# Token rows written to the regions of their experts during attention, in an attention and mixture-of-experts layer on one core

## The chip, the cores and the metric

One core of a Trainium2 chip. The metric is device time in microseconds of one execution. A profiled execution gives the trace. PE is TensorE, DVE VectorE, ACT ScalarE, POOL GpSimd, SP SyncE, which only issues DMAs here.

## The reference

A block of pre-norm attention and a mixture of experts, each with its residual, on four sequences of 512 tokens of width 512 (2048 tokens), all in float32.

```
x = x + attention(layernorm(x))     # 16 heads of 32; rotary, layernorm of q and k,
                                    # causal (q.k)^4 / row sum, output projection
h = layernorm(x)
scores = sigmoid(h @ gate_weight.T)           # 16 experts in 4 groups
# two groups by the sum of their two best, then 4 experts in them
w = 2.5 * scores[chosen] / sum(scores[chosen])
y_e = (silu(h @ g_e.T) * (h @ u_e.T)) @ d_e.T # hidden width 256
x = x + sum_e w_e * y_e + shared(h)           # shared: one more such expert
```

## The kernel before, in words

**Attention** runs as four batches of one sequence, `sequence(b, before)` on each engine; three of them are one loop. A batch has 16 steps (4 groups of 4 heads, 4 blocks of keys). In a step PE makes scores, ACT and DVE raise them to the fourth power into `s_p4` (two buffers), POOL multiplies the diagonal block by the causal mask (L851, four a step, counted in `p4_masked`), and PE then makes the product with v and the row sums (L552), which free the buffer for the step after next. Batch b carries the routing of batch b-1 in its steps: DVE's group and expert choices (steps 1 to 6), `choice_places` (8, place of each choice within its expert, from PE's counts in `places`), `place_rows` (9 to 12, one-hot rows), then PE's `table` (15), which adds token numbers into a table of expert by place, `slot_tab`. SP meanwhile brings the experts in, ACT and DVE split them into two float16 parts, and SP stores them in `w_scratch`. At a batch's end the normalised rows (two float16 parts, packed) go to `xn_scratch`, in `vtok`'s place, and the routing weights beside them (`store_weights`, 16 of 32 columns).

**The mixture** runs over 96 tiles of 128 rows. Tiles 0 to 15 are the tokens in order, with the shared expert, and their result plus residual is stored to `out`; the last batch's routing (`routing(t)`) is done between them, up to t=10. Tiles 16 to 95 (TB=16, RT=80) are the routed ones: as many as needed for each expert in turn, the rest empty. `find_tiles` and `find_rows` make for each tile the expert's number (`expert_id`) and the row numbers (`row_id`); what is not used names spare rows behind the tokens.

A tile on PE is `gate_up` (three quarters), `hidden_T` of the tile before, the last quarter, `gather_T` of the next (transposes, L597), `down` of the tile before (L627). ACT copies the transposes and makes silu; DVE's `hidden` scales and splits, `output` scales the result into `yy[par]`. For routed tiles POOL writes the row numbers (`gidx`), gathers the rows by an indirect DMA (L879) into one of two `xg` buffers, picks the weight of the tile's expert by `weight` (L866), and later adds the result rows into `out` by an indirect DMA (L885) four tiles behind. Each scatter-add waits until all earlier ones have landed (`added`), because another expert may add to the same token; `yy` is also free only then. SP's `load_down` (L394) waits for `y_ps` of the tile two before, reads the expert's number and loads its down weights.

Engines work their own list in order. The order of the issues on POOL and SP is written out by hand. The line that orders the scatter-adds in `step` of POOL is:

```
                pool.wait_ge(y_sb, t.at(-3))
                pool.wait_ge(added, t.at(-4 - TB) * 16)
                scatter_numbers(t.plus(-3))
                scatter(t.plus(-4))
```

Of the kernel before, what the change touches and what calls it, by code (L numbers as in the profile page):

```python
# [50 lines left out]
WC = 32  # L51
XW = E + WC
# [6 lines left out]
JB = T // P  # L59
NCOL = NX * JB  # L60
CH = NCOL // P
# [3 lines left out]
class Tile:  # L65


    def __init__(self, r, lo):
        self.r, self.lo, self.par = r, lo, lo % 2

    def at(self, d=0):

        return self.lo + d if self.r is None else self.r * 2 + (self.lo + d)
# [4 lines left out]
    def uses(self, d=0):  # L78

        return self.lo // 2 + 1 + d if self.r is None else self.r + (self.lo // 2 + 1 + d)  # L80
# [11 lines left out]
def tile_pairs(eng, lo, hi, step):  # L92

    with eng.Fori(0, (hi - lo) // 2) as r:
        step(Tile(r, lo))
        step(Tile(r, lo + 1))


def constants():
# [18 lines left out]
    col = np.arange(NCOL).reshape(CH, P).T  # L118
    c["col_piece"] = col % JB
    c["col_onehot"] = (col // JB)[:, :, None] == e[None, None, :]  # L120
    c["col_id"] = np.repeat((col // JB + 1)[:, :, None], P, 2)
    c["token"] = np.arange(1, T + 1).reshape(TB, P).T
    c["free_row"] = (T + 1 + np.arange(P))[:, None]
# [3 lines left out]
def build(nc, x, w_qkv, w_out, ln_scale, ln_bias, gate_w, expert_bias, w_experts, cst, out):  # L127
    ctx = ExitStack()
    with ctx:
# [5 lines left out]
        xn_dram = nc.dram_tensor("xn_scratch", [T + P, XW], I32, kind="Internal").ap()  # L135
# [6 lines left out]
        EARLY = 5  # L142
# [30 lines left out]

        wrow = sb("wrow", [P, MB, WC])
        slot_tab = sb("slot_tab", [P, CH, P])
        seen = sb("seen", [P, MB + 1, NX])
        row_id = sb("row_id", [P, RT], I32)
        expert_id = sb("expert_id", [P, RT], I32)
        oh4 = sb("oh4", [P, MB * TOPK * NX])
        tmp4 = sb("tmp4", [P, MB])  # L180
        tile_hot = sb("tile_hot", [P, CH, RT])
        d16, d16i, d2 = sb("d16", [P, 2, NX]), sb("d16i", [P, 2, NX], I32), sb("d2", [P, 3, CH])
        free = sb("free", [P, RT])
# [5 lines left out]
        qkn = sa("qkn", [P, 2 * E])  # L189
        s_p4 = sa("s_p4", [P, 2, HG, N])  # L190
# [6 lines left out]
        ra = sa("ra", [P, MB * TOPK, P], F16)  # L197
        rb = sa("rb", [P, MB * TOPK, NCOL], F16)
        cmp = rb[:].rearrange("p i n -> p (i n)").bitcast(F32)
# [8 lines left out]
        xn16 = vtok[:].rearrange("p m e -> p (m e)").bitcast(F16).rearrange("p (m h e) -> p m h e", m=MB, h=2)  # L208
# [68 lines left out]

        FIRST = 11  # L280
        def all_tiles(eng, step, routing):
            for t in range(FIRST):
                step(Tile(None, t))
# [1127 lines left out]
```

## Time and profile before

| | us |
|---|---|
| median of 3 runs | 1276.63 (1271.21 to 1283.46) |
| profiled execution | 1274.74 |
| its span, first to last instruction | 1273.0 |
| granted clock of TensorE, mean | 0.883 |

How to read the rows below: a timeline row has the start and the duration in us, the engine, the source line, the operation and its tiles (output<-input), and in brackets the idle time of the engine before it with what ended that. SPq is SP's queue, where a row is the issue of a DMA. A row of a source line gives shortest, median and longest in ns and the first and last start; "DMA to landing" is from the issue to the landing. A wait row gives who waited for what: total us, times, longest. A row of a DMA queue gives packets, MB, and the time that its packets took as a share of 16 engines.

### The profile page before, as it was taken

Reading aid. Unit: us, or ns where it says so; the run is one execution under the profiler, and the core shown is the slowest. Engines: PE = TensorE matmul, PEld = TensorE weight load, DVE = VectorE, ACT = ScalarE, POOL = GpSimd, SP = SyncE. Lnnn points to the kernel's source line nnn. Section 1 sums busy time; section 2 is a strip of 40 time slices with the busy share of each in tenths; the row PEclk is TensorE's granted clock in tenths of the full one; section 3 lists DMA queues with packets and bytes.
Section 4 is the critical chain, followed back from the end, with each engine's and each line's share of the span. In section 5 each row is a group of like instructions: output and inputs, shape, how many; then the busy total and the mean of one; then the engine's idle time right before and its main releaser. Section 6 shows DMA issues by size and latency. Waiting matters only on the chain. (4 is left out here: it accounts for less than half of the span.)

```text
span 1273.0 us, 21652 instructions
## 1 busy us (share of the span) xinstructions
PE 1011.8 (79%) x5786; PEld 478.0 (38%) x5787; DVE 804.6 (63%) x1709; ACT 516.6 (41%) x950; POOL 433.8 (34%) x670
## 2 busy tenths in 40 slices
PE   5957798676997669876687879888888888878883
PEld 2422245122443214442235445444444334434441
DVE  2867687788695895858865866544455445445552
ACT  2376434655246452345634324333333323333331
POOL 0035300444003450004520001555555555555552
PEclk9977898678996679967887889899999989999996
DMA  8015430224501337202445787777887777777884
GB/s 324 1 50 171 168 140 1 100 101 150 185 0 50 133 116 290 108 1 99 149 151 186 246 323 246 174 184 177 190 185 188 187 159 185 180 176 183 190 182 83
DMA packets 76791, 194.43 MB, mean 153 GB/s; under 512 B 9920, under 2 KB 11072, under 8 KB 75328
## 3 DMA queue, kind: packets, MB, share of 16 engines
q1 hardware_dynamic: 58816, 150.58, 34.4%
q0 software_dynamic: 17920, 43.26, 18.8%
q8 instruction: 17, 0.28, 0.1%
q14 instruction: 38, 0.31, 0.1%
HBM read 132.72 MB, written 61.10 MB: 152 GB/s over the span
## 5 line engine op out<-in xcount | busy, mean ns | idle before, releaser
L851 POOL TENSOR_TENSOR s_p<-s_p,c_causal 128x128 f32<-128x128 f32 x256 | 171.2, 695 | 482.0 <-DVE s_p L1188 478.0
L606 PE MATMUL bank<-arena,xgT 128*128 (+1 forms) x1152 | 285.9, 386 | 3.7 <-ACT xgT L815 3.1
L552 PE MATMUL bank<-s_p,vtok 128*32 128x128 f32 (+3 forms) x512 | 121.9, 603 | 96.0 <-DVE arena L1138 55.6
L462 PE MATMUL bank<-arena 128*128 128x512 f32 x384 | 172.1, 607 | 5.4 <-DVE arena L1158 3.4
L808 ACT ACTIVATE hT<-bank 128x512 f16<-128x512 f16 x96 | 57.3, 597 | 275.7 <-PE bank L616 275.7
L606 PEld LDWEIGHTS bank<-arena,xgT 128*128 128x128 f16 x1152 | 108.8, 99 | 131.9 <-issue 42.5
L627 PE MATMUL bank<-wd,hT 128*128 128x512 f16 x576 | 149.2, 398 | 0.7 <-ACT hT L808 0.7
L885 POOL DMA_INDIRECT out<-yy,sidx x80 | 128.7, 1609 | 46.0 <-issue 45.0
L1367 DVE TENSOR_SCALAR yy<-bank,hsc 128x512 f32<-128x512 f32 x80 | 60.0, 750 | 129.6 <-DMA out<-yy,sidx 114.2
L768 ACT ACTIVATE arena<-bank 128x512 f32<-128x512 f32 (+3 forms) x256 | 97.9, 436 | 98.6 <-PE bank L538 71.6
L815 ACT ACTIVATE xgT<-bank 128x1024 f16<-128x1024 f16 x96 | 98.2, 1023 | 84.3 <-PE bank L597 81.1
L597 PE MATMUL bank<-ident,xg 128*128 128x128 f16 x768 | 62.2, 227 | 68.2 <-DMA xg<-xn_scratch,gidx 68.1
L462 PEld LDWEIGHTS bank<-arena 128*128 128x128 f32 x384 | 73.6, 195 | 95.9 <-issue 95.8
L1188 DVE TENSOR_TENSOR s_p<-arena 128x512 f32<-128x512 f32 (+3 forms) x128 | 64.1, 527 | 61.5 <-ACT arena L768 57.9
L879 POOL DMA_INDIRECT xg<-xn_scratch,gidx x80 | 85.9, 1073 | 40.4 <-issue 38.9
L1327 DVE TENSOR_TENSOR hh<-sg,bank 128x256 f32<-128x256 f32 x96 | 40.4, 420 | 77.1 <-ACT sg L824 76.3
L597 PEld LDWEIGHTS bank<-ident,xg 128*128 128x128 f16 x768 | 48.1, 101 | 106.8 <-DMA xg<-xn_scratch,gidx 99.7
L552 PEld LDWEIGHTS bank<-s_p,vtok 128*32 128x32 f32 x512 | 27.4, 122 | 158.4 <-POOL s_p L851 89.9
L552 PE MATMUL bank<-s_p,ones 128*32 128x128 f32 (+3 forms) x512 | 83.8, 576 | 0.0
L1131 DVE SCALAR_TENSOR_TENSOR arena<-arena 128x768 f16<-128x768 f32 x68 | 77.9, 1146 | 0.0
L538 PE MATMUL bank<-arena 32*128 32x512 f16 (+3 forms) x768 | 59.9, 366 | 21.7 <-DVE arena L1144 11.0
L627 PEld LDWEIGHTS bank<-wd,hT 128*128 128x128 f16 x576 | 54.4, 102 | 51.6 <-issue 8.3
(154 smaller groups left out, 1362.9 us busy)
## 6 DMA issues: line engine op xcount, KB each, us to landing
wd<-w_scratch SPq DMA_DIRECT2D x82, 512.0 KB, 4.2
arena<-w_experts SPq DMA_DIRECT2D x34, 768.0 KB, 5.9
w_scratch<-arena SPq DMA_DIRECT2D x34, 768.0 KB, 4.5
arena<-w_scratch SPq DMA_DIRECT2D x17, 1024.0 KB, 8.1
xin<-x SPq DMA_DIRECT2D x5, 1024.0 KB, 9.2
arena<-x SPq DMA_DIRECT2D x4, 1024.0 KB, 6.6
x_scratch<-arena SPq DMA_DIRECT2D x4, 1024.0 KB, 4.4
xn_scratch<-vtok SPq DMA_DIRECT2D x4, 1024.0 KB, 5.1
```

The source lines that it names most:

```text
L462: mm = pe.matmul(bank[w][:], xnT[:, c, m * P:m * P + P], wqkv[:, c, w * E:w * E + E], start=(c == 0), stop=(c == EC - 1))
L552: mm = pe.matmul(bank[6 + n][r, P * kb:N], w, s_p4[:, (i - 1) % 2, j, 0:N - P * kb], start=(kb == 0), stop=(kb == MB - 1), skip_group_chec ...
L597: mm = pe.transpose(oct16(bank[k])[:, c], xg[:, k, 0:E].bitcast(F16)[:, c * P:c * P + P], ident16[:])
L606: mm = pe.matmul(bank[2 + k][:], xgT[:, k, xh * EC + c, :], w, start=(c == 0 and xh + wh == 0), stop=(c == EC - 1 and xh == 1))
L627: mm = pe.matmul(bank[5 + k][:], hT[:, k, hh_ * FC + c, :], wd[:, k, wh, c, :], start=(c == 0 and hh_ + wh == 0), stop=(c == FC - 1 and hh ...
L768: act.activation(s_sq[:, j, 0:N - P * kb], bank[j][:, 0:N - P * kb], ACT.Square, scale=1.0 / (QS * QS)).then_inc(sq_done, 1)
L815: act.activation(xgT[:, k], oct16(bank[k]), ACT.Copy).then_inc(gT_sb, 1)
L851: pool.tensor_tensor(d, d, C["causal"][:], ALU.mult).then_inc(p4_masked, 1)
L879: pool.indirect_dma_start(out=xg[:, k], out_offset=None, in_=xn_dram, in_offset=bass.IndirectOffsetOnAxis(ap=gidx[:, k:k + 1], axis=0)).th ...
L885: pool.indirect_dma_start(out=out, out_offset=bass.IndirectOffsetOnAxis(ap=sidx[:, k:k + 1], axis=0), in_=yy[:, k], in_offset=None, comput ...
L1131: dve.scalar_tensor_tensor(out=halves[:, j, 1, a], in0=stage[:, j, a], scalar=WS, in1=halves[:, j, 0, a], op0=ALU.mult, op1=ALU.subtract). ...
L1188: dve.tensor_tensor(s_p4[:, i % 2, j, 0:N - P * kb], s2, s2, ALU.mult).then_inc(p4_done[0], 1)
```

## The change

The place of a token's row in the list of its expert is now also its address. Each expert has a region of T+128 rows in a new DRAM tensor `xs_scratch`, and behind them is one more of spare rows. A row is 514 words: the packed normalised row, the token's number, its weight for that expert. In attention, after the masks of steps 9 to 12, POOL writes the rows of the batch before into the regions by plain indirect DMAs, four a step (one for each 128 tokens, round k for the k-th choice), and before each round rewrites the weight column of `xrow`, for which the round before must have landed. The last batch's sixteen are issued during the shared tiles, and behind them sixteen more that fill 128 rows behind each expert's last. The one-hot rows, PE's table and its products, `find_rows`, the gather, `wr` and `store_weights` go. `find_tiles` finds for each tile the expert, the row offset, and the count of scatter-adds of the other parity that it must wait for. SP loads a routed tile as 128 rows in one piece, four buffers. A scatter-add waits for the one two before, and for the one just before only where the expert changes or the tile is empty. `EARLY`, the experts loaded before the last batch, is 4 and not 5.

```diff
+XW = E + 2
+CAPR = T + P
+XROWS = NX * CAPR + NX * P
...
-        EARLY = 5
+        EARLY = 4
...
             def load_rows(t):
-                k = t.par
-                if not t.below(2):
-                    sp.wait_ge(gT_ps, t.at(-1))
-                sp.dma_start(xg[:, k, 0:E], xn_dram[bass.ds(t.at() * P, P), 0:E]).then_inc(rows_in[k], 16)
+                q = t.quarter
+                if not t.below(4) and t.below(TB + 4):
+                    sp.wait_ge(gT_ps, t.at(-3))
...
+                at = sp.value_load(row_off[0:1, bass.ds(t.at(-TB), 1)], min_val=0, max_val=XROWS - P)
+                if t.below(TB + 4):
+                    sp.wait_ge(h_ready, t.at(-3))
+                else:
+                    sp.wait_ge(numbers, t.at(-1 - TB))
+                sp.dma_start(xg[:, q].bitcast(I32), xs_dram[bass.ds(at, P), :]).then_inc(rows_in[q], 16)
...
+                if b == 0:
+                    sp.wait_ge(spare_ready, 1)
+                    for j in range(NX):
+                        at = NX * CAPR + j * P
+                        sp.dma_start(xs_dram[at:at + P, :], spare[:].bitcast(I32)).then_inc(spare_out, 16)
...
+            def routed_step(t):
+                if not t.is_(NT - 2) and not t.is_(NT - 1):
+                    load_rows(t.plus(2))
+                load_down(t)
+
             sp.wait_ge(ids_ready, 1)
+            sp.wait_ge(spare_out, 16 * NX)
+            sp.wait_ge(scattered, 16 * (B * MB * TOPK + NX))
+            load_rows(Tile(None, TB))
+            load_rows(Tile(None, TB + 1))
...
             def sequence(b, before):
                 for m in range(MB):
                     act.wait_ge(qkv_ps, b * (3 * MB) + (3 * m + 3))
-                    if m == 0 and before is not None:
-                        act.wait_ge(xn2_out, b * 16)
...
+            def row_weights(b, k):
+                if k == 0:
+                    pool.wait_ge(places_ready, b + 1)
+                else:
+                    pool.wait_ge(scattered, b * (ROUND * TOPK) + k * ROUND)
+                pool.tensor_tensor(xrow[:, :, E + 1], w4[:, :, k], ones[:, 0:MB], ALU.mult).then_inc(tails, 1)
+
+            def place_rows(k):
+                for m in range(MB):
+                    pool.indirect_dma_start(out=xs_dram, out_offset=bass.IndirectOffsetOnAxis(
+                        ap=place_id[:, m, k:k + 1], axis=0), in_=xrow[:, m].bitcast(I32), in_offset=None).then_inc(scattered, 16)
+
+            def sequence(b, before):
                 for i in range(NG * MB):
+                    k = i - 9
+                    if before is not None and 0 <= k < TOPK:
+                        row_weights(before, k)
                     for j in range(HG):
                         pool.wait_ge(p4_done[j % 2], b * (NG * MB * 2) + (2 * i + j // 2 + 1))
...
                         pool.tensor_tensor(d, d, C["causal"][:], ALU.mult).then_inc(p4_masked, 1)
+                    if before is not None and 0 <= k < TOPK:
+                        place_rows(k)
...
+            for k in range(TOPK):
+                row_weights(B - 1, k)
+                pool.wait_ge(tails, (B - 1) * TOPK + (k + 1))
+                place_rows(k)
+            pool.wait_ge(ids_ready, 1)
+            for e in range(NX):
+                pool.indirect_dma_start(out=xs_dram, out_offset=bass.IndirectOffsetOnAxis(ap=spare_idx[:, e:e + 1], axis=0),
+                                        in_=spare[:].bitcast(I32), in_offset=None).then_inc(scattered, 16)
+            def row_numbers(t):
+                q = t.quarter
+                pool.tensor_tensor(sidx[:, q:q + 1], xg[:, q, E:E + 1].bitcast(I32), zero[:], ALU.add).then_inc(numbers, 1)
...
+            def step(t):
+                k, n = t.par, t.plus(-TB)
...
+                pool.wait_ge(numbers, n.at(1))
                 if not t.below(TB + 2):
+                    pool.wait_ge(added[k], n.uses(-1) * 16)
+                if not t.is_(TB):
+                    pool.wait_ge(added[1 - k], others)
+                if not t.is_(NT - 2) and not t.is_(NT - 1):
+                    pool.wait_ge(rows_in[t.plus(2).quarter], t.plus(2).rounds() * 16)
+                pool.wait_ge(y_sb, t.at(1))
+                row_numbers(t.plus(2))
+                scatter(t)
...
             def find_tiles():
...
+                per_tile = cmp[:, 0:RT * NX].rearrange("p (t e) -> p t e", t=RT)
+                dve.tensor_tensor(per_tile, end.unsqueeze(1).to_broadcast([P, RT, NX]),
+                                  C["iota"][:, 0:RT].unsqueeze(2).to_broadcast([P, RT, NX]), ALU.is_le)
...
+                dve.tensor_reduce(past, per_tile, AX_X, ALU.add)
...
+                dve.tensor_tensor(per_tile, per_tile, nt.unsqueeze(1).to_broadcast([P, RT, NX]), ALU.mult)
...
+                dve.tensor_reduce(rows, per_tile, AX_X, ALU.add)
+                dve.tensor_tensor(same[:, 1:RT], past[:, 1:RT], past[:, 0:RT - 1], ALU.is_equal)
...
+                dve.scalar_tensor_tensor(out=same[:, 1:RT], in0=same[:, 1:RT], scalar=-16.0, in1=C["others"][:, 1:RT],
+                                         op0=ALU.mult, op1=ALU.add)
...
+                dve.tensor_copy(others_in[:, 1:RT], same[:, 1:RT])
```

## Rows read from the trace of the kernel before

**Rows 1.** The page: busy time of engines; the software queue

```profile
PE 1011.8 (79%) x5786; PEld 478.0 (38%) x5787; DVE 804.6 (63%) x1709; ACT 516.6 (41%) x950; POOL 433.8 (34%) x670
...
q0 software_dynamic: 17920, 43.26, 18.8%
```

**Rows 2.** Waits from 785 us on: total us, times, longest

```profile
DVE yy L1367 <- DMA out<-yy,sidx: 114.2, 67, 4.9
PEld bank L597 <- DMA xg<-xn_scratch,gidx: 99.7, 66, 4.4
```

**Rows 3.** Timeline of routed tiles: start us, us, instruction, idle before it

```profile
1001.48 1.46 PE L627 MATMUL bank<-wd,hT 128*128 128x512 f16 x6
...
1004.09 0.55 SPq L394 DMA_DIRECT2D wd<-w_scratch  x1
...
1006.04 1.60 POOL L885 DMA_INDIRECT out<-yy,sidx  x1 [0.54 <-issue]
...
1010.98 0.18 POOL L875 COPY sidx<-row_id 128x1 int32 x1 [1.01 <-DMA out<-yy,sidx]
...
1012.55 0.62 PE L597 MATMUL bank<-ident,xg 128*128 128x128 f16 x8 [0.82 <-DMA xg<-xn_scratch,gidx]
```

**Rows 4.** Timeline of PE and DVE, first routed tiles

```profile
785.65 2.11 PE L606 MATMUL bank<-arena,xgT 128*128 x9
...
788.92 1.46 PE L627 MATMUL bank<-wd,hT 128*128 128x512 f16 x6
790.36 2.11 PE L606 MATMUL bank<-arena,xgT 128*128 x9
...
791.51 0.75 DVE L1358 SCALAR_TENSOR_TENSOR yy<-bank,hsc,x1r 128x512 f32<-128x512 f32 x1
...
816.21 1.04 PE L597 MATMUL bank<-ident,xg 128*128 128x128 f16 x8 [3.40 <-DMA xg<-xn_scratch,gidx]
```

**Rows 5.** Timeline of PE, the last tile's gate and up

```profile
1245.18 2.11 PE L606 MATMUL bank<-arena,xgT 128*128 x9
```

**Rows 6.** Source lines L885 (scatter-add) and L879 (gather), with landing

```profile
L885 POOL DMA_INDIRECT out<-yy,sidx x80: 1571/1605/1811, 800.7 to 1265.1; - x80
...
DMA to landing us min/median/max: 4.4/4.9/6.7
...
L879 POOL DMA_INDIRECT xg<-xn_scratch,gidx x80: 972/1074/1225, 776.4 to 1239.2; - x80
...
DMA to landing us min/median/max: 3.2/3.7/6.0
```

**Rows 7.** Timeline of POOL, masks of attention: last batch, then first batch

```profile
621.55 2.71 POOL L851 TENSOR_TENSOR s_p<-s_p,c_causal 128x128 f32<-128x128 f32 x4 [6.47 <-DVE s_p L1188]
...
634.78 2.94 POOL L851 TENSOR_TENSOR s_p<-s_p,c_causal 128x128 f32<-128x128 f32 x4 [1.87 <-DVE s_p L1188]
645.64 5.39 POOL L851 TENSOR_TENSOR s_p<-s_p,c_causal 128x128 f32<-128x128 f32 x8 [7.91 <-DVE s_p L1188]
...
117.38 2.65 POOL L851 TENSOR_TENSOR s_p<-s_p,c_causal 128x128 f32<-128x128 f32 x4 [3.86 <-DVE s_p L1188]
...
129.09 2.16 POOL L851 TENSOR_TENSOR s_p<-s_p,c_causal 128x128 f32<-128x128 f32 x3 [0.24 <-ACT s_p L760]
```

**Rows 8.** Timeline of DVE and PE in the shared tiles

```profile
703.54 1.22 DVE L995 TENSOR_TENSOR rb<-rb,c_tie 128x1024 f32<-128x1024 f32 x1
...
726.94 0.42 DVE L1327 TENSOR_TENSOR hh<-sg,bank 128x256 f32<-128x256 f32 x1
...
742.35 3.60 PE L498 MATMUL bank<-ra,rb 128*128 128x128 f16 x32 [5.03 <-DVE rb L1103]
```

**Rows 9.** DMA queues, 735 to 776 us

```profile
q1 hardware_dynamic: 5549, 13.11, 89.3%
```

**Rows 10.** DMA issues, whole span: count, KB each, median landing

```profile
wd<-w_scratch SPq DMA_DIRECT2D x82, 512.0 KB, 4.2
...
xg<-xn_scratch SPq DMA_DIRECT2D x16, 256.0 KB, 4.0
```

More of the change, by code:

```diff
@@ L89, in shared, with tile_fours @@
         return self.lo < TB
[L92 to L96, printed above, removed]
+def tile_fours(eng, lo, hi, step):
+    with eng.Fori(0, (hi - lo) // 4) as r:
+        for k in range(4):
+            step(Tile(r, lo + k))
 def constants():
@@ L398, in shared_step @@
             def shared_step(t):
-                if t.r is not None or t.lo < TB - 2:
+                if t.below(TB - 2):
                     load_rows(t.plus(2))
@@ L589, in gather_T @@
                 k = t.par
[L590 to L593 removed]
+                pe.wait_ge(rows_in[t.quarter], t.rounds() * 16)
                 if not t.below(2):
@@ L785, in sequence @@
                 copy_first(b + 1, 3)
+                if before is not None:
+                    act.wait_ge(xn2_out, b * 16)
+                    act.wait_ge(scattered, b * (16 * MB * TOPK))
                 for m in range(MB):
@@ L883, in scatter @@
-            def scatter(t):
-                k = t.par
-                pool.indirect_dma_start(out=out, out_offset=bass.IndirectOffsetOnAxis(ap=sidx[:, k:k + 1], axis=0),
-                                        in_=yy[:, k], in_offset=None, compute_op=ALU.add).then_inc(added, 16)
-            def weight_and_rows(t):
-                weight(t.plus(-2))
-                pool.wait_ge(weights_here, t.at(-1 - TB))
-                pool.wait_ge(numbers, t.at(-1 - TB) * 2 if not t.below(TB + 4) else t.at(2 - TB))
-                if t.is_(NT - 1):
-                    gather_numbers(t.plus(-1), again=True)
-                else:
-                    gather_numbers(t.plus(1))
-                gather(t)
@@ L926, in _ @@
             pool.wait_ge(zeros_out, 16)
[L927 to L948 removed]
+            for t in range(TB, TB + 2):
+                pool.wait_ge(rows_in[t % 4], Tile(None, t).rounds() * 16)
+                row_numbers(Tile(None, t))
+            for t in range(TB, TB + 4):
+                step(Tile(None, t))
+            tile_fours(pool, TB + 4, NT - 4, step)
+            for t in range(NT - 4, NT):
+                step(Tile(None, t))
+            for k in range(2):
+                pool.wait_ge(added[k], 16 * RT // 2)
         @block.vector
@@ L1266, in find_tiles @@
                 dve.drain()
[L1267 to L1272 removed]
+                dve.tensor_tensor(end, base, nt, ALU.add)
@@ L1297, in routing @@
+                dve.drain()
+                dve.scalar_tensor_tensor(out=rows, in0=past, scalar=float(CAPR), in1=rows, op0=ALU.mult, op1=ALU.add)
+                dve.drain()
+                dve.tensor_scalar(past, past, 1.0, float(NX), ALU.add, ALU.min)
+                dve.tensor_copy(row_off[:], rows)
+                dve.drain()
+                dve.tensor_copy(expert_id[:], past).then_inc(ids_ready, 1)
             def routing(t):
```

310 lines of the change are left out of this document (93 added, 217 removed).

## The prediction

> **What bounds the kernel now.** I read the page first. PE is busy for 79% of the span and the software DMA queue, through which POOL's gathers and scatter-adds go, holds 18.8% of the 16 engines [rows 1]: neither figure names a limit, so the stages have to be read one by one. The list of waits, cut to the time after 785 us, shows two DMA waits at the top: VectorE before its routed output (114.2 us, 67 times, for the scatter-add that still reads the output buffer) and TensorE before the transposes of the gathered rows (99.7 us, 66 times) [rows 2].
>
> The timeline of one routed tile shows why. A scatter-add starts at 1006.04; what waits for its landing starts at 1010.98, 4.94 us later; a copy of 0.18 and a gap of about 0.5 follow before the next scatter-add. Each may start only when the one before has landed, so the ring is 4.94 + 0.2 + 0.5 = 5.7 us per tile. Between two of them POOL must also fit the gather, so that PE sits idle until the rows come (0.82 us at 1012.55) [rows 3]. What PE could do alone is seen where neither transfer binds yet: the gate-up groups of the first routed tiles start at 785.65 and 790.36, 4.71 us apart, and after an idle stretch of 3.40 us the same eight transposes take 1.04 us, at the lower clock, where 0.62 is usual [rows 3, 4]. From 785.65 to the last tile's gate-up at 1245.18 there are 79 intervals of 459.5/79 = 5.82 us [rows 4, 5]. So the routed stage is bound by the chain of scatter-adds, about 1.1 us a tile above PE's pace. From 1245.18 to the end of the span at 1273.0 it is 27.8 us more.
>
> **The change, part by part.** *Row writes in attention (batches 1 to 3).* The four groups of four indirect writes are on POOL, between the causal masks of steps 9 to 12, and before the masks of steps 10, 11 and 12 POOL now waits until the previous group has landed (the weight column of xrow is about to be rewritten). Behind that wait stand the masks, for them PE's value product, for that the s_p4 buffer of ACT and DVE two steps on: nothing can get past by more than a step. No plain indirect write is in the trace. Its issue is bounded by the gather (1.07 us, with a gap of 0.16 taken: 1.2) and the scatter-add (1.6 us and a gap of 0.5: 2.1), its landing by their medians, 3.7 and 4.9 [rows 6]. It has the direction of the one and the plain copy of the other, so I take the middle, 1.6 and 4.4. A cycle is then: masks 2.6 (the groups of four take 2.6 to 2.9 [rows 7]), three issues 4.8, landing of the last 4.4, waking POOL and writing the weight column 0.5: 12.3 us. Ends: 2.6 + 3.6 + 3.7 + 0.4 = 10.3 and 2.6 + 6.3 + 4.9 + 0.7 = 14.5.
> Before, the masks of step 9 end at 624.26 and those of step 12 at 637.72, so three cycles took 13.5 us; the masks of step 13 start 7.9 us later [rows 7]. After, three cycles take 36.9 (+23.4) and step 13 starts after four issues, 6.4 (-1.5). DVE's one-hot rows and PE's table product go (2.0 us of PE late in the batch) and the arithmetic before step 9 gets about 0.7 shorter: -2.7. That is +19.2 a batch, **+58 for three** (ends +35 and +83; the other batches repeat these times). The freed DVE time can't be cashed in, because POOL is now late first: the first batch, which has no routing work in it, goes from step 9 to step 12 in 11.2 us (120.03 to 131.25) [rows 7], so even with free writes the gain is only about 6 us a batch, 18 in all, the bound below nothing.
> A page of the Trainium skill speaks to the landing: "DMA: Bandwidth & Descriptors", section "Anatomy of one DMA", gives a software DMA about 2.0 us plus its bytes over 436 GB/s, by which 263 KB would land in an estimated 2.6 us. The scatter-adds of this trace need 4.9 and the gathers 3.7 [rows 6], so the trace doesn't agree. By the rule three landings a batch would be 1.8 shorter each and this term some +42.
>
> *Shared tiles and the start of the routed ones.* Before, the first routed gate-up is at 785.65. DVE: the table product and its wait go (PE waited 5.03 us for DVE at 742.35 and then took 3.60 [rows 8]), as do 2.7 us around the two later products. find_tiles grows: four passes over 128x1280 elements at 1.22 us per 1024 [rows 8] are 6.2 with drains, and some fifteen small operations make it about 10.5, all between tile 4 and tile 5. Hidden(5) moves from 726.94 [rows 8] to about 736; with 4.6 us a tile from there, the routed stage could start at 783, 3 us earlier. POOL: the last batch's writes start when the places are known, near 722. Three rounds of 4.8 + 4.4 + 0.5 = 9.7 make 751; four more rows and the sixteen fillers, twenty issues of 1.6, end at 783; the last lands at 786; SP's load 0.1 + 4.0 [rows 10] and 1.8 from the transposes to the next gate-up give 792. DMA: the sixteen engines are 89% busy with SP's queue alone here [rows 9], some 50 us of the 61 to 783, plus 2.9 for the expert that is no longer loaded early; the software queue held 18.8% of 1273 us for 160 transfers, 1.5 us each [rows 1], so 32 more are 48. If they simply add, 101 us of transfers from 722 end at 823. I take 810, about the middle of 792 and 823: **+24** (ends -3 and +37). The sixteen fillers of the first batch are issued beside other work on SP and cost nothing on the path; were there no cover they would be 16 x 1.5 = 24 us. ACT's copy of v no longer waits for the store of the normalised rows: PE has other products there, so nothing.
>
> *The routed loop.* The gather is replaced by a load on SP issued two tiles ahead, and a scatter-add waits only for the one two before while the expert is the same. The stall that goes is replaced by a longer ring of the row and down-weight loads. SP now issues the rows of tile u+4 only after POOL's row_numbers, which follow y of tile u, and the down weights of u+2 stand behind that on SP's queue. The last shared output was written at 792.26, 6.6 us after the gate-up of the next tile [rows 4]; then row_numbers 0.4, the row load's issue and the reading of the expert's number 1.6 (before, the number and the wake alone took 1002.94 to 1004.09, 1.15, and an issue 0.55 [rows 3]), landing 4.7 (4.2 is the median [rows 10], and rows and scatter-add now start together with it): 13.3 from a gate-up to the down product two tiles on, which is due 3.3 after its own gate-up (785.65 to 788.92 [rows 4]). So 2T = 10.0, **5.0 us a tile**; bounds 4.7 (PE) and 5.6 (if the landing is 5.9). Counted from the reference on its own inputs, 73 of the 80 tiles hold tokens, of 15 experts, and 7 are fillers: 14 changes of expert and 7 fillers stay in series, at the old ring of 5.7. 58 x 5.0 + 21 x 5.7 = 410 against 459.5, -50. At the end only one or two scatter-adds are outstanding and not four: output after 9.5, scatter 0.9, lag 2, and 7.9 for the last one and the end as before, 20.3 for 27.8, -7.5. **-57** (ends -75 and -22).
>
> Sum: +58 + 24 - 57 = +25. The profiled execution took 1274.7 us (span 1273.0), so 1299 to 1300; it is 1.9 below the median of the three times shown, 1276.6, and I give 1299.
>
> **The rivals.** *Faster: the row writes are cheap.* Place: POOL between the masks of steps 9 and 13. Price: at the gather's own figures a cycle is 10.3 us and attention loses 35; if the DMA engines overlap the two queues, the routed start is POOL's 792 (+6), and the routed loop runs at PE's 4.7 (-75): 1274.7 - 34 = 1241. The point of decision is a cycle of about 10 us with the other terms as I have them: then attention costs 33 and all cancels. For it speaks the gather's 1.07 and 3.7 [rows 6]; against it that the writes go to HBM like the scatter-add and that attention has its own expert traffic. *No difference.* Attention at +40, start at +12, routed at -57: 1270. *Slower still, the change doesn't do what it says.* Two overlapped scatter-adds share the sixteen engines with the loads and each lands so much later that a pair takes twice the old ring: routed keeps 5.8 and only the end gains, -10 in all: 1274.7 + 58 + 24 - 10 = 1347. Against it: at 1.5 us of engine time a scatter-add leaves room inside 5 us.
>
> **How the numbers follow.** Forecast 0.53 (its own range 1275 to 1330), cheap writes 0.20, no difference 0.17, serial all the same 0.10. The terms' ends taken together reach 1232 and 1373; all at one end is unlikely, so the range is 1246 to 1342. About 1% is what a measurement of this kernel can tell from no change. Faster by over 1% takes the first rival and the edge of the others: 0.22; slower by over 1% most of the forecast and the last rival, 0.58; within it 0.20.
>
> **What would show it.** Right: in the attention of batches 1 to 3 the masks wait for DMA on xs_scratch three times a batch, with step 9 to 12 in 30 us or more and not 13.5; PE's idle time before the value product grows there; the first routed gate-up comes some 20 us later than the end of the shared tiles allows; routed tiles are 5.0 apart and DVE's wait of 114.2 us for the scatter is nearly gone. Wrong: a mask-to-mask cycle under 10 us, a routed start before 795 (less attention's growth), or routed tiles still 5.7 apart within one expert.

## The result, and the profile after

The kernel after takes 1299.88 us (median of 10 runs, 1296.79 to 1307.65) against 1274.18 for the kernel before beside it: ratio 1.0205, 95% interval 1.0174 to 1.0236. That is 2% slower. The profiled execution has a span of 1296.2 us, 23.2 longer than before. The page:

```profile
PE 996.2 (77%) x5650; PEld 476.4 (37%) x5651; DVE 763.9 (59%) x1574; ACT 516.8 (40%) x950; POOL 385.2 (30%) x525
...
q0 software_dynamic: 17920, 42.04, 17.1%
```

TensorE, VectorE and GpSimd got less to do than in [rows 1], ScalarE the same, and the time rose. A table by stage says where. Each border is a PE row: the first gate-up with shared weights, the first with routed ones, the last one. The first row here is the kernel before's; its other two are in [rows 4, 5].

```profile
689.42 1.03 PE L606 MATMUL bank<-arena,xgT 128*128 128x512 f16 x2 [1.94 <-ACT xgT L815]
...
721.05 1.03 PE L602 MATMUL bank<-arena,xgT 128*128 128x512 f16 x2 [1.94 <-ACT xgT L801]
...
843.82 3.21 PE L602 MATMUL bank<-arena,xgT 128*128 x9
...
1269.93 2.11 PE L602 MATMUL bank<-arena,xgT 128*128 x9
```

| us | before | after | difference | predicted |
|---|---|---|---|---|
| attention (to the first shared gate-up) | 689.4 | 721.05 | +31.6 | +58 |
| shared tiles (to the first routed one) | 96.2 | 122.8 | +26.6 | +24 |
| routed tiles (79 intervals) | 459.5, 5.82 each | 426.1, 5.39 each | -33.4 | -50 |
| end | 27.8 | 26.3 | -1.5 | -7.5 |
| span | 1273.0 | 1296.2 | +23.2 | +25 |

So the total is right and two of its terms are not: attention was overstated by 26 us, the routed gain with the end by 23, and the errors cancel. The batches of attention, by the starts of their output projections, grew by 13.0, 9.7 and 8.7 us.

**Attention.** POOL's timeline in the last batch:

```profile
637.81 2.65 POOL L857 TENSOR_TENSOR s_p<-s_p,c_causal 128x128 f32<-128x128 f32 x4
640.63 1.00 POOL L843 DMA_INDIRECT xs_scratch<-xrow,place_id  x1 [0.16 <-issue]
...
644.96 0.96 POOL L843 DMA_INDIRECT xs_scratch<-xrow,place_id  x1 [0.30 <-issue]
651.76 0.20 POOL L838 TENSOR_TENSOR xrow<-w,ones 128x4 f32<-128x4 f32 x1 [5.85 <-DMA xs_scratch<-xrow,place_id]
651.91 1.68 POOL L857 TENSOR_TENSOR s_p<-s_p,c_causal 128x128 f32<-128x128 f32 x4
...
657.60 0.96 POOL L843 DMA_INDIRECT xs_scratch<-xrow,place_id  x1 [0.30 <-issue]
660.72 0.20 POOL L838 TENSOR_TENSOR xrow<-w,ones 128x4 f32<-128x4 f32 x1 [2.16 <-DMA xs_scratch<-xrow,place_id]
...
670.12 3.15 POOL L857 TENSOR_TENSOR s_p<-s_p,c_causal 128x128 f32<-128x128 f32 x4
```

A write is issued in 0.96 us with a gap of 0.30. In steps 10 and 11 POOL comes late, finds all four masks' inputs there and takes 1.68 us for them, not 2.65; in step 12 it takes 3.15. The landing is seen twice: 6.8 us from the issue at 644.96, while a store and a load of experts were on SP's queue, and 3.1 from the one at 657.60, when that queue moved nothing. From the end of the masks of step 9 (640.5) to those of step 12 (673.3) it is 32.8 us, and 32.5 and 31.1 in the two batches before; 36.9 were predicted, and it was 13.5 in the kernel before [rows 7]. The waits of the whole execution:

```profile
POOL xrow L838 <- DMA xs_scratch<-xrow,place_id: 46.7, 12, 7.1
...
PE bank L553 <- POOL s_p L857: 96.4, 47, 9.9
```

Twelve waits are three in each of four batches: 30.8 us of the 46.7 in attention, 15.9 among the shared tiles. PE's wait for POOL's masks was 40.0 us in 44 times in the kernel before.

**The shared tiles.** PE was busy 83.1 us there before and 85.9 after, at granted clocks of 0.91 and 0.85: what grew is above all idle time, from 13.2 to 36.9. PE's timeline has three holes where before it never waited for a load, all for a load of SP:

```profile
809.24 1.03 PE L593 MATMUL bank<-ident,xg 128*128 128x128 f16 x8 [10.73 <-DMA xg<-xn_scratch]
...
821.93 1.03 PE L593 MATMUL bank<-ident,xg 128*128 128x128 f16 x8 [5.25 <-DMA xg<-xn_scratch]
...
841.48 0.62 PE L593 MATMUL bank<-ident,xg 128*128 128x128 f16 x8 [3.95 <-DMA xg<-xs_scratch]
```

PE also waits for DVE, whose `find_tiles` (757.96 to 769.34, 11.4 us) now stands between two tiles; the longest of these waits is 9.6 us:

```profile
PE bank L612 <- DVE h L1284: 15.4, 4, 9.6
```

That wait is made up again. The gate-up of tile 11 before and after:

```profile
762.73 2.11 PE L606 MATMUL bank<-arena,xgT 128*128 128x512 f16 x9
...
795.53 2.11 PE L602 MATMUL bank<-arena,xgT 128*128 128x512 f16 x9
```

Counted from the first shared gate-up these are 73.3 and 74.5 us: the kernel before stood still for DVE and its table product at 742.35 [rows 8], where the one after runs on. From here to the first routed gate-up it is 22.9 us before and 48.3 after, and 25.4 of the 26.6 us lie there: PE is idle for 21.2 us (the three holes and 1.25 for DVE) and busy for 27.1 instead of 23.0, at a granted clock of 0.81 and not 1.00.

Why the rows come late stands in SP's timeline. The two issues at 785.32 store expert halves, and the next issue on SP comes when they have landed, 15.3 us after SP was through with them:

```profile
785.32 1.37 SPq L324 DMA_DIRECT2D w_scratch<-arena  x2
802.01 0.33 SPq L338 DMA_DIRECT2D xg<-xn_scratch  x1
```

L336, behind the stores, waits for them to land, since the experts' weights are read back from there, and the rows and residuals of the shared tiles stand behind it (DVE waited 24.5 us for residuals). The kernel before has the same wait in the same place:

```profile
SPq L343 <- DMA w_scratch<-arena: 10.1, 1, 10.1
```

It cost PE nothing there. After, it is 5 us longer, and the loads behind it are slower: the rows of shared tiles land in 7.2 us at the median, where it was 4.0 [rows 10]. The 16 DMA engines are 91% busy from 753.6 to 843.8.

**The routed tiles.** Two tiles, where the down product has to wait:

```profile
988.33 0.18 POOL L876 TENSOR_TENSOR sidx<-xg,zero 128x1 int32<-128x1 int32 x1 [3.75 <-DVE yy L1304]
988.66 1.56 POOL L880 DMA_INDIRECT out<-yy,sidx  x1 [0.16 <-issue]
988.68 0.35 SPq L345 DMA_DIRECT2D xg<-xs_scratch  x1
...
989.95 0.56 SPq L398 DMA_DIRECT2D wd<-w_scratch  x1
...
995.33 0.55 SPq L398 DMA_DIRECT2D wd<-w_scratch  x1
...
1000.36 1.47 PE L623 MATMUL bank<-wd,hT 128*128 128x512 f16 x6 [0.39 <-DMA wd<-w_scratch]
```

The two waits of [rows 2] are nearly gone, as the change says (DVE waits for a scatter-add once, 3.8 us). In their place stands the chain that the prediction named: row number, row load, and 1.27 us behind it the down weights, which land 5 us after their issue, at the product that needs them. On the page of the kernel before, the group of that product had 0.7 us of idle time before it; now:

```profile
L623 PE MATMUL bank<-wd,hT 128*128 128x512 f16 x576 | 147.1, 394 | 43.4 <-DMA wd<-w_scratch 22.3
```

### The profile page after: what moved, and what is told of

Read it like the earlier page. It is cut to its first block and busy times, and to the rows that moved or that the text cites. A ratio compares the mean times of both kernels' runs of the same rounds, so it can differ in the third digit from the quotient of the medians.

```text
span 1296.2 us, 20849 instructions
## 1 busy us (share of the span) xinstructions
PE 996.2 (77%) x5650; PEld 476.4 (37%) x5651; DVE 763.9 (59%) x1574; ACT 516.8 (40%) x950; POOL 385.2 (30%) x525
## 5 line engine op out<-in xcount | busy, mean ns | idle before, releaser
L857 POOL TENSOR_TENSOR s_p<-s_p,c_causal 128x128 f32<-128x128 f32 x256 | 160.3, 652 | 414.8 <-DVE s_p L1132 410.7
L553 PE MATMUL bank<-s_p,vtok 128*32 128x128 f32 (+3 forms) x512 | 126.3, 627 | 135.0 <-POOL s_p L857 96.4
L623 PE MATMUL bank<-wd,hT 128*128 128x512 f16 x576 | 147.1, 394 | 43.4 <-DMA wd<-w_scratch 22.3
L880 POOL DMA_INDIRECT out<-yy,sidx x80 | 125.2, 1565 | 19.8 <-issue 19.8
L876 POOL TENSOR_TENSOR sidx<-xg,zero 128x1 int32<-128x1 int32 x82 | 15.0, 184 | 316.2 <-DMA out<-yy,sidx 157.3
L623 PEld LDWEIGHTS bank<-wd,hT 128*128 128x128 f16 x576 | 51.6, 100 | 100.7 <-issue 40.4
L553 PE MATMUL bank<-s_p,ones 128*32 128x128 f32 (+3 forms) x512 | 88.5, 581 | 0.0
L593 PEld LDWEIGHTS bank<-ident,xg 128*128 128x128 f16 x768 | 52.8, 101 | 44.1 <-DMA xg<-xn_scratch 17.0
```

The costliest lines, as they stand in the source:

```text
L553: mm = pe.matmul(bank[6 + n][r, P * kb:N], w, s_p4[:, (i - 1) % 2, j, 0:N - P * kb], start=(kb == 0), stop=(kb == MB - 1), skip_group_chec ...
L593: mm = pe.transpose(oct16(bank[k])[:, c], xg[:, t.quarter, 0:E].bitcast(F16)[:, c * P:c * P + P], ident16[:])
L623: mm = pe.matmul(bank[5 + k][:], hT[:, k, hh_ * FC + c, :], wd[:, k, wh, c, :], start=(c == 0 and hh_ + wh == 0), stop=(c == FC - 1 and hh ...
L857: pool.tensor_tensor(d, d, C["causal"][:], ALU.mult).then_inc(p4_masked, 1)
L880: pool.indirect_dma_start(out=out, out_offset=bass.IndirectOffsetOnAxis(ap=sidx[:, q:q + 1], axis=0), in_=yy[:, k], in_offset=None, comput ...
```

## The experiments

They ran on three chips, and each ratio is to the kernel before on the same chip: 1263.64 us for one weight, rounds apart, halves earlier and down weights ahead; 1264.85 for no writes in attention, no writes of the last batch, no waits across and all in series; 1273.14 for the last three. The kernel after ran beside none of them. Stages are read from one profile each. Kernels whose attention is that of after reached the shared tiles at 719.7 to 724.9, and those whose shared stage is that of after took 121.3 to 127.2 us for it, so a few us of a stage mean nothing.

### What in the writes costs attention

**One weight for all rounds**: the column is written once, so no round waits for a landing. It holds the first choice's weight for all four.

```diff
-                if k == 0:
-                    pool.wait_ge(places_ready, b + 1)
-                else:
-                    pool.wait_ge(scattered, b * (ROUND * TOPK) + k * ROUND)
+                if k:
+                    return
+                pool.wait_ge(places_ready, b + 1)
...
```

> The weight column is written once a batch, not four times (all four rounds of a batch carry the first choice's weight), so POOL no longer waits for a round to land; the sixteen issues stay where they are. Theory A, the landings between the rounds are what attention pays for: in the changed kernel POOL waited 46.7 us for them, 30.8 of it in the three batches, and of the 31.6 us that the first shared tile came later (721.05 for 689.42) 20 to 28 go; time about 1275. Rival, the sixteen issues themselves (1.27 us apart, 20 us a batch) hold the masks up: the first tile stays at 715 or later and the time falls by 5 us at most.

Measured: 1269.81, ratio 1.0049 (1.0027 to 1.0073). The first shared gate-up is at 691.5; in the kernel after it is at 721.05, and in the two kernels with its attention on the same chip at 724.8 and 724.9. So the landings cost some 30 to 33 us, a little more than the 20 to 28 expected. The shared stage stays at 121.3.

**The rounds two steps apart**, in steps 9, 11, 13 and 15.

```diff
-                    k = i - 9
+                    k = {9: 0, 11: 1, 13: 2, 15: 3}.get(i, -1)
```

> The rounds are issued after steps 9, 11, 13 and 15 instead of 9 to 12; nothing else differs, and the result is the same. A round has a whole step to land. Theory A: the waits of POOL for a landing in attention fall from 30.8 us to under 5 and the first shared tile comes 20 to 28 us earlier, near 697; time about 1276. Rival, the issues hold the masks up: little changes, first tile 715 or later. If it comes out earlier than the kernel that writes the weight once, then clustering of the issues costs too.

Measured: 1290.18, ratio 1.0203 (1.0143 to 1.0262), where the kernel after has 1.0205. Attention ends at 705.75, 15 to 19 us earlier, but the shared stage (126.4) and the routed one (433.4) took longer, and the ratio shows no gain. POOL's waits in attention, after first and then this one (us, times, longest):

```profile
POOL xrow L838 <- DMA xs_scratch<-xrow,place_id: 30.8, 9, 6.1
```

```profile
POOL xrow L838 <- DMA xs_scratch<-xrow,place_id: 30.8, 9, 4.7
```

The waits did not shrink; under 5 us were expected. POOL is late itself: the masks that were to cover the landing are already due when it comes to them, so they take 1.7 us (at 636.69) and the next wait begins. Distance in steps is little distance in time for an engine that is behind. Why attention is still 15 us shorter with the same total of waits isn't taken apart; in the last batch some masks behind a wait take 2.9 us again (at 642.73), so that part of the waiting lies where POOL would have had to wait for its inputs too.

**No writes in attention.** The rows of batches 0 to 2 aren't written and the routed tiles take spare rows and fixed row numbers, with the same traffic.

```diff
-                    if before is not None and 0 <= k < TOPK:
+                    if False:
                         place_rows(k)
...
```

> The row writes of the first three batches are left out altogether, with their waits; routed tiles load the spare rows and scatter to fixed rows 0 to 511. The last batch's writes and the fillers stay. It bounds what attention pays for the writes: by both theories the first shared tile comes at about 672, since the first batch, which has no routing, goes from step 9 to 12 in 11.2 us where the kernel before took 13.5, and the one-hot rows and PE's table are gone (6 us a batch under the kernel before's 689.4). If it stays near 689, the removed DVE and PE work was worth nothing.

Measured: 1246.64, ratio 0.9849 (0.9804 to 0.9893). The first shared gate-up is at 665.56, 54 to 56 us before the 719.7 to 721.4 of the three kernels with after's attention on the same chip. So the writes cost 55 us in three batches, of which 30 to 33 are the landings and the remaining 22 to 25 the issues with what hangs on them; and taking the one-hot rows and the table product out, without anything in their place, gains 24 us on the kernel before (689.4), 8 a batch. About 672 was expected. That 55 less 24 gives the +31.6 of the table is so by construction and shows nothing more.

### What holds the shared tiles

**The last expert halves stored earlier**, after shared tile 5.

```diff
-            for n in range(NH - 2, NH):
-                store_half(n)
+                if t == 5:
+                    for n in range(NH - 2, NH):
+                        store_half(n)
```

> The stores of the last expert's two halves are issued after shared tile 5 and not after tile 9; nothing else differs. In the changed kernel SP waits for them to land from 786.7 to 802.0, and behind that wait stand the rows and residuals of the next shared tiles (PE idle 10.73 and 5.25 us, DVE 15.2). Theory B, the shared stage is long because of that wait in SP's order: 12 to 16 us go, time about 1286, and the stretch from the first shared to the first routed gate-up falls from 122.8 to about 108. Rival, the DMA engines are simply full with 32 more transfers: the stall moves to the next load, under 4 us are won.

Measured: 1297.59, ratio 1.0262 (1.0189 to 1.0335); the shared stage takes 119.4 for 122.8, which is at the edge of what equal kernels show (121.3 to 127.2). The 12 to 16 us expected did not come. SP's long wait is gone from its list, and the loads have become slower instead. Issues from 700 to 850 us, KB each and the median time to landing, after and then this one:

```profile
arena<-w_scratch SPq DMA_DIRECT2D x13, 1024.0 KB, 8.4
...
xg<-xn_scratch SPq DMA_DIRECT2D x16, 256.0 KB, 7.2
```

```profile
arena<-w_scratch SPq DMA_DIRECT2D x13, 1024.0 KB, 10.2
...
xg<-xn_scratch SPq DMA_DIRECT2D x16, 256.0 KB, 8.4
```

**No writes of the last batch, no fillers**: the 32 indirect writes behind attention are left out, and the routed tiles take spare rows and fixed row numbers.

```diff
-            for k in range(TOPK):
-                row_weights(B - 1, k)
-                pool.wait_ge(tails, (B - 1) * TOPK + (k + 1))
-                place_rows(k)
...
```

> The last batch's sixteen row writes and the sixteen fillers are left out, those of the first three batches stay; routed tiles load the spare rows and scatter to fixed rows. Theory B, these 32 transfers make SP's wait for the last expert's stores long: first shared to first routed gate-up falls from 122.8 to 96 to 100 us, near the 96.2 of the kernel before. Rival, the stretch is long because of find_tiles on DVE and the order of SP's loads: it stays over 110.

Measured: 1284.15, ratio 1.0156 (1.0109 to 1.0204); the stage takes 109.7, 13 less. PE's waits in it:

```profile
PE bank L613 <- DVE h L1280: 16.4, 5, 9.5
PE bank L594 <- DMA xg<-xs_scratch: 5.0, 1, 5.0
PE bank L594 <- DMA xg<-xn_scratch: 3.8, 2, 3.3
```

PE's wait for shared rows fell from 16.0 to 3.8 us, though SP still waits 12.1 for its stores. So the 32 writes cost 13 us or somewhat more, by what they add to the DMA engines' work: their queue held 27.6% of the 16 engines for the 90 us from 753.6 to 843.8, 25 us in all.

```profile
q0 software_dynamic: 2560, 8.42, 27.6%
```

The 13.5 us that stay are not `find_tiles`: DVE's 9.5 at one place is there, but the gate-up of tile 11 is 72.9 us behind the first, as in the kernel before. They lie behind it: the first routed rows, which SP only asks for at the seam (5.0), the 3.8 for shared rows, 2.6 in three short waits for DVE, and 2.5 of slower products at a granted clock of 0.93 for 1.00.

### What holds the routed tiles

**Down weights ahead of the rows** on SP.

```diff
             def routed_step(t):
+                load_down(t)
                 if not t.is_(NT - 2) and not t.is_(NT - 1):
                     load_rows(t.plus(2))
-                load_down(t)
```

> In each routed step SP loads the down weights of tile t before it waits to load the rows of tile t+2; nothing else differs. Theory C, the down weights are late because they stand behind the rows and their wait for POOL's row numbers: the 43.4 us that PE is idle before the down product fall under 10, the routed interval falls from 5.39 to about 5.0 us (30 us in all), time about 1270. Rival, the scatter-adds that wait in series at changes of expert set the pace by way of the row numbers: the rows become late instead, PE waits before the transposes, and less than 8 us are won.

Measured: 1260.47, ratio 0.9973 (0.9942 to 1.0004), the same as the kernel before. The routed stage takes 382.6, 4.84 a tile, 43.5 less than after; 30 were expected. The same group of the page, and what PE now waits for there:

```profile
L623 PE MATMUL bank<-wd,hT 128*128 128x512 f16 x576 | 147.0, 394 | 0.7 <-ACT hT L794 0.7
...
PE bank L593 <- DMA xg<-xs_scratch: 11.6, 11, 2.0
```

All 43.4 us of idle time before the down product were the order of two issues. The changes of expert and the fillers, still in series here, can cost PE 12 us at most: it is busy for 370.6 of the 382.6, and nearly all the rest is this wait for rows. The rows are issued two tiles ahead and land in 3.6 us at the median.

**No waits across the parities**: a scatter-add never waits for the one just before; the row numbers are fixed ones, so the result leaves out where the rows belong.

```diff
-                if not t.is_(TB):
-                    pool.wait_ge(added[1 - k], others)
...
```

> Scatter-adds wait only for the one two before, never for the one just before; they go to fixed rows 0 to 511, four tiles in turn, so that neighbours never meet. The result leaves out where the rows belong. It bounds what the series at changes of expert and in the empty tiles costs: I expect 21 x 0.7 = 15 us less, routed interval about 5.2 and the tail 3 us shorter, time about 1282. If 30 us or more go, the series and not the loads on SP is what the routed stage still waits for.

Measured: 1280.67, ratio 1.0101 (1.0048 to 1.0154). The routed stage takes 416.1 (10 less), the end 19.4 (7 less). The 21 places in series therefore cost 17 us, 10 of them in the stage, and 5.27 us a tile stay without them: most of what the stage lacks is not theirs.

**All scatter-adds in series**, every tile taken as a change of expert.

```diff
-                dve.scalar_tensor_tensor(out=same[:, 1:RT], in0=same[:, 1:RT], scalar=-16.0, in1=C["others"][:, 1:RT],
+                dve.scalar_tensor_tensor(out=same[:, 1:RT], in0=same[:, 1:RT], scalar=0.0, in1=C["others"][:, 1:RT],
```

> The change's overlap alone is undone: every scatter-add waits for the one before (the 16 that is taken off the count within an expert is 0). If the overlap is what the routed stage gains by, the interval goes from 5.39 back to 5.8 or more (the old ring of 5.7, and 33 us are lost); time about 1330. Rival, the gain came from the rows loaded ahead by SP: it stays near 5.4 and the time within 5 us of the changed kernel.

Measured: 1388.1, ratio 1.097 (1.0913 to 1.1028); 6.51 a tile, where 5.8 or a little more was expected. The overlap is worth 88 us in this order of issues, and without it the kernel would be far behind the old one's 5.82.

**In series, with the down weights first**: the same scalar, and the two lines swapped as above.

> Down weights first, and every scatter-add in series. With the changed kernel's order, series cost 88 us (6.51 us an interval for 5.39), more than the old ring of 5.7 explains. Theory D: that is because the wait for the scatter-add before also holds up the row numbers, behind them SP's row load and behind that the down weights, so that a tile's ring holds both. With the down weights taken out of it, the interval falls to the scatter-add ring, 5.7 to 5.9, and the time is about that of the kernel before plus 20 (1290). Rival: serial scatter-adds are slow by themselves beside the loads, and it stays over 6.3.

Measured: 1377.54, ratio 1.0813 (1.0756 to 1.0869); 6.31 a tile. POOL's timeline:

```profile
1101.69 0.18 POOL L876 TENSOR_TENSOR sidx<-xg,zero 128x1 int32<-128x1 int32 x1 [4.52 <-DMA out<-yy,sidx]
1102.34 1.56 POOL L880 DMA_INDIRECT out<-yy,sidx  x1 [0.47 <-issue]
1107.64 0.18 POOL L876 TENSOR_TENSOR sidx<-xg,zero 128x1 int32<-128x1 int32 x1 [3.74 <-DMA out<-yy,sidx]
...
1114.12 0.18 POOL L876 TENSOR_TENSOR sidx<-xg,zero 128x1 int32<-128x1 int32 x1 [4.27 <-DMA out<-yy,sidx]
```

The ring (from one scatter-add to the next) is 5.95 and 6.48 here. The theory that down weights alone made it long falls: swapping them gave 0.2 a tile, and the interval did not come down to 5.7 to 5.9. The landing is 5.5 at the median, where it was 4.9 [rows 6]. What makes it longer isn't settled.

### Putting it together

**The weights in the row.** The row gets four weights and four expert numbers more, and DVE picks the weight of the tile's expert in `hidden`. No column is rewritten, so no round waits: one write a step in steps 9 to 15, nine behind them, the last batch's sixteen in a row. The down weights go first.

```diff
-XW = E + 2
+XW = E + 9
...
+                    if before is not None and i >= 9:
+                        place_row(i - 9)
+                if before is not None:
+                    for n in range(NG * MB - 9, MB * TOPK):
+                        place_row(n)
...
+                    dve.scalar_tensor_tensor(out=wsel[:, k, 0:4], in0=xg[:, t.quarter, E + 5:E + 9],
+                                             scalar=ended[:, 0, bass.ds(t.at(-TB), 1)], in1=xg[:, t.quarter, E + 1:E + 5],
+                                             op0=ALU.is_equal, op1=ALU.mult)
```

> A full version for the same result. A row carries all four weights and expert numbers of its token, DVE picks the weight of the tile's expert (two small operations more a tile), so no column is rewritten and no round waits for a landing; the writes are issued one after each of steps 9 to 15 and nine after step 15, where POOL has no masks; and SP loads the down weights first, as in the run that did that alone. From the parts: attention gets back the landings (29.5 us by the run with one weight) and most of the issues (26 us between that run and the one without writes), so the first shared tile comes near 670; the routed stage takes 383 to 390 us; the shared stage 118 to 122. Sum: span about 1210, ratio to the kernel before 0.95 to 0.96. If the issues cost wherever they stand, the first tile is at 690 and the ratio 0.97; if the two DVE operations are on the path, the routed interval is 5.0 or more instead of 4.84.

Measured: 1198.68, ratio 0.9423 (0.9387 to 0.9459): 5.8% faster than the kernel before, and a little better than the 0.95 to 0.96 expected.

```profile
602.28 2.65 POOL L845 TENSOR_TENSOR s_p<-s_p,c_causal 128x128 f32<-128x128 f32 x4 [5.29 <-DVE s_p L1123]
605.10 1.00 POOL L834 DMA_INDIRECT xs_scratch<-xrow,place_id  x1 [0.16 <-issue]
606.12 2.24 POOL L845 TENSOR_TENSOR s_p<-s_p,c_causal 128x128 f32<-128x128 f32 x4
...
643.13 0.96 POOL L834 DMA_INDIRECT xs_scratch<-xrow,place_id  x1 [0.30 <-issue]
```

POOL again waits for DVE before the masks of step 9, so it is ahead there, and a write behind each step's masks costs attention nothing: the first shared gate-up is at 664.86, where the kernel without any writes in attention has 665.56. The run changes two things in attention at once, the rewritten column and the place of the issues; their shares aren't separated beyond the runs above. The routed tiles take 381.0, 4.82 each, with PE busy for 371 us; the shared stage still takes 119.5. It is what remains.

**And the first routed rows asked for earlier**, in the last two rounds of SP's loop over the shared tiles.

```diff
+                if t >= TB - 1:
+                    load_rows(Tile(None, t + 1))
```

> The version before this, and SP issues the rows of the first two routed tiles two shared steps earlier, ahead of the stores of the last shared results. PE waited 3.95 us for them at the seam in the changed kernel (4.98 without the last writes, so it is SP's order and not the DMAs); these 4 us should go, ratio lower by 0.003. If the wait for all row writes is then met late, nothing changes or the stores behind it are late and it gets slower by a few us.

Measured: 1193.17, ratio 0.9368 (0.9332 to 0.9403). The shared stage takes 116.3, 3.2 less, and PE waits 1.5 us at the seam and not 5.6; the profiled spans of the two are the same (1193.5 and 1193.7), and the intervals of their ratios overlap, so the further 5 us of the median are not shown.

## Why the prediction was right, and where it was not

The forecast was 1299 and slower by over 1%; the time is 1299.9. That agreement is better than its reasons: by the table its terms were off by -26.4, +2.6, +16.6 and +6.0 us, which add to about -1, and that they do is luck.

**The cycle of the row writes** was right in its mechanism (masks, issues, a landing, the column, three times a batch) and mis-sized in two of its terms. The nine cycles take 10.7 us on average, not 12.3, and 14 of the 26 us by which attention was overstated are these. Issues are 1.27 apart, not 1.6: 1.0 us of a cycle. The masks take 2.0 on average (1.68 in six of the nine steps), not 2.6: 2.6 was read from rows in which POOL waits for each mask's input, and a late POOL mostly finds all four ready. The landing was well sized: 4.4 on average of the nine that POOL waited for, between 2.8 and 7.0.

The section "Anatomy of one DMA" of the Trainium skill's "DMA: Bandwidth & Descriptors", cited in the prediction, makes it an estimated 2.6 us for such a write. The shortest of the 64 landings was 2.7 and the median 3.4, so the trace agrees with it for the quickest writes, and not for those beside traffic on SP's queue (6.8 at 644.96).

**The rest of the miss in attention**, 12 us, lies outside these cycles. Steps 0 to 9 got 1.2 us a batch shorter and not 0.7. Steps 12 to 15 took 12.4 to 14.1 us where they took 18.1; 3.5 was taken off for them and 4.0 to 5.7 went. And from step 15 to the next batch the prediction took nothing off, while 6.6 us went in all, 5.4 of them at one place: between batches 2 and 3 PE of the kernel before waited 3.44 us for DVE (at 513.56), and after it did not. Whether that comes of the change no run shows. The step "only about 6 us a batch" with free writes was too low in total (24 us, 8 a batch), and 6.3 of the 24 are at that same place. The prediction was right that this gain is for the most part not to be had beside the waits: 3.8 us a batch of it lie in steps 9 to 12, where POOL is now late.

**The start of the routed tiles** came out as sized (+26.6 for +24) on another path; this is luck. The 24 was the middle of two ends, and neither decided. POOL's last filler is issued at 811.19, near the 783 of the sum once attention's 31.6 is added, and no tile waited for it: the routed rows were waited for 3.95 us, which is SP's own late request. The transfers don't simply add to 101 us either: 48 was put down for the 32 writes, by the price of gathers and scatter-adds, and their queue held the engines for 25. What happened is PE waiting for shared rows (16.0) and the first routed rows (4.0), and slower products after these holes (4.2). The 10.5 us for `find_tiles` took 11.4, and the prediction had it right that it does not delay the routed tiles. That SP's wait for its stores, 10.1 us in the kernel before and harmless there, would become the place where the shared rows run late was not in the prediction at all. Taking it away alone gives 3 us at most, since the loads then get slower; leaving out the 32 writes gives 13.

**The routed tiles** failed in one term. "2T = 10.0" used a landing of 4.7 for the down weights; the median is 5.3, and the same sum then gives 13.9 - 3.3 = 10.6, 5.3 us a tile. The run without waits across the parities measured 5.27, and 79 times 0.27 is 21 us. The other step, "14 changes of expert and 7 fillers stay in series, at the old ring of 5.7", was put at 21 x 0.7 = 15 us and cost 10 in the stage, by the same run. Its picture was too simple all the same: the row number waits for the landing, the row load for the number and the down weights for the row load, so a late scatter-add also delays PE's weights, and POOL waited 42 times for a landing before a row number, not 21:

```profile
POOL sidx L876 <- DMA out<-yy,sidx: 157.3, 42, 5.6
```

In series all through, a tile costs 6.3 to 6.5, not 5.7. What the prediction did not see is that the ring of 5.0 or 5.4 was a matter of the order of two issues: with the down weights first it is 4.84, near PE's pace.

**The end** gave 1.5 and not 7.5. The sum of 20.3 us had no fillers in series in it; without them the end is 19.4, and they cost 7:

```profile
1268.10 0.18 POOL L876 TENSOR_TENSOR sidx<-xg,zero 128x1 int32<-128x1 int32 x1 [4.40 <-DMA out<-yy,sidx]
...
1275.02 0.33 POOL L876 TENSOR_TENSOR sidx<-xg,zero 128x1 int32<-128x1 int32 x1 [4.71 <-DMA out<-yy,sidx]
...
1286.73 1.57 POOL L880 DMA_INDIRECT out<-yy,sidx  x1 [0.47 <-issue]
```

The last tiles are fillers, each in series. When the last gate-up starts (1269.93), the scatter-add of 1268.75 is under way and three more are to come, four in all, where one or two were predicted.

**The rivals.** Cheap writes: in attention this rival was nearer than the forecast. An issue was near the gather's price, a cycle 10.7 us where it had 10.3 and the forecast 12.3, and attention lost 31.6 where it had 35 and the forecast 58. It fell by its other terms, a routed start of +6 and routed tiles at PE's pace. No difference: it had attention at +40, the start at +12 and the routed part with the end at -57; attention did better than that, the start (+26.6) and the routed part (-34.9) did worse. In series all the same: within an expert the scatter-adds do overlap (all in series cost 88 us more), and it fell.

Of the signs named ahead, step 9 to 12 in over 30 us, the three waits a batch for the row writes, PE's longer wait for the masks (96.4 us for 40.0) and DVE's wait for the scatter-add nearly gone held; tiles 5.0 apart did not.

## What to carry to other kernels

When one buffer column is rewritten between rounds of a DMA, each round waits for a landing on an engine that has other work; put all versions into the payload and choose where it is read, and the rounds need not wait (here, with the issues spread one to a step, 56 us of 1300). In a queue that serves several consumers, order the issues by who needs them first: a load with two tiles of slack must not stand ahead of one with none (43 us by the order of two lines). And when a prediction's total comes out right, check it stage by stage before believing its reasons.

## What the hardware showed that was not expected

- Plain indirect writes of 128 rows of 2 KB cost POOL 0.97 us at the median and a gap of 0.30 when in a row, over a third less than scatter-adds (1.56).
- The 32 such writes behind attention held the 16 DMA engines for 25 us, 0.8 each; a gather or scatter-add of the kernel before held them for 1.5 (18.8% of 1273 us for 160 of them [rows 1]).
- The landing of such a write went from 2.7 to 8.0 us (median 3.4) in one execution: 6.8 with a store and a load of experts on SP's queue, 3.1 with nothing there. A load of 257 KB with rows in one piece landed in 2.7 at the median among the routed tiles, and loads of 256 KB needed 7.2 among the shared ones.
- A scatter-add landed in 4.9 us at the median before, 5.3 after and 5.5 where all were in series.
